# Segment maxima a turn ahead of their products, and scores' row one-hots three sets ahead

**Trace summary.** The page is one execution under the profiler, slowest core; times in us unless marked ns, Lnnn a source line. Parts: engine busy times, 40 slices in busy tenths (PEclk is TensorE's granted clock), DMA queues, the critical chain, the costliest instruction groups (busy, mean ns, idle before and its releaser), DMA issues. The chain is left out here.

```text
span 10349.3 us, 308524 instructions
## 1 busy us (share of the span) xinstructions
PE 8097.8 (78%) x93825; PEld 6641.3 (64%) x93826; DVE 8014.5 (77%) x16711; ACT 4511.3 (44%) x9126; POOL 1392.5 (13%) x1711
## 2 busy tenths in 40 slices
PE   2335668858887557999967997998999779579996
PEld 0232226747776447999965665447999756378886
DVE  4997778979998666666668997777888777878887
ACT  0220002246664115666644443886777556333333
POOL 0110002200000004666630000000000012100000
PEclk7555555579998558999988998999999889799998
DMA  2000004524443112333326886884555300000000
GB/s 56 0 4 11 5 5 152 181 93 161 162 161 124 37 37 102 124 122 122 125 71 213 274 271 215 291 291 139 144 143 145 102 6 6 3 4 3 3 3 14
DMA packets 613604, 1067.61 MB, mean 103 GB/s; under 512 B 121042, under 2 KB 266713, under 8 KB 607126
## 3 DMA queue, kind: packets, MB, share of 16 engines
q1 hardware_dynamic: 489510, 892.28, 27.2%
q10 hardware_dynamic: 113040, 161.93, 4.2%
q0 software_dynamic: 10976, 12.53, 0.4%
HBM read 870.64 MB, written 195.84 MB: 103 GB/s over the span
## 5 line engine op out<-in xcount | busy, mean ns | idle before, releaser
L2583 POOL TENSOR_TENSOR acc<-acc,m_sum 128x544 f32<-128x544 f32 (+1 forms) x637 | 810.7, 1273 | 1222.1 <-ACT m_sum L2550 1181.8
L2447 DVE TENSOR_TENSOR m_msg<-m_vps,m_msg 128x512 f32<-128x512 f32 (+1 forms) x637 | 427.5, 671 | 416.4 <-PE m_vps L2488 378.6
L2512 PE MATMUL m_sps<-m_msg,m_oh 128*128 128x136 f32 x4900 | 697.5, 286 | 0.0
L2919 PE MATMUL u_sps<-u_r,u_oh 128*128 128x129 f32 x4900 | 657.3, 276 | 29.0 <-ACT u_r L2875 29.0
L1545 ACT COPY sp_adj_x<-sp_aps_x 128x512 f32<-128x512 f32 (+1 forms) x637 | 362.4, 569 | 722.1 <-PE sp_aps_x L1516 722.1
L1532 PE MATMUL sp_out_x<-x,sp_adj_x 128*128 128x128 f32 x4802 | 671.5, 284 | 0.0
L2152 PE MATMUL s_qps<-q_parts,s_oht 128*128 128x128 bf16 x7203 | 511.8, 220 | 198.0 <-DVE s_oht L1599 146.0
L1516 PE MATMUL sp_aps_x<-sp_ohw_x,sp_oh_x 128*128 128x128 bf16 x7350 | 536.3, 221 | 166.5 <-DVE sp_ohw_x L1483 166.4
L2903 PE MATMUL u_zps<-fcs,u_a 128*128 128x128 f32 x4916 | 654.7, 276 | 7.3 <-ACT u_a L2868 7.3
L2919 PEld LDWEIGHTS u_sps<-u_r,u_oh 128*128 128x128 f32 x4900 | 598.4, 192 | 38.1 <-issue 38.1
L2512 PEld LDWEIGHTS m_sps<-m_msg,m_oh 128*128 128x128 f32 x4900 | 610.1, 191 | 0.0
(11 more groups left out here) (590 smaller groups left out, 19807.1 us busy)
## 6 DMA issues: line engine op xcount, KB each, us to landing
u_e<-e_tiles SPq DMA_DIRECT2D x591, 256.0 KB, 2.8
e_tiles<-t_es ACTq DMA_DIRECT2D x588, 256.0 KB, 4.2
g_e<-e_tiles SPq DMA_DIRECT2D x588, 256.0 KB, 4.5
s_rows<-bucket_rows SPq DMA_DIRECT2D x148, 768.0 KB, 4.1
m_rows<-bucket_rows SPq DMA_DIRECT2D x148, 768.0 KB, 4.1
bs_krow<-bucket_keys SPq DMA_DIRECT2D x50, 1600.0 KB, 6.9
t_rows<-bucket_rows SPq DMA_DIRECT2D x148, 384.0 KB, 5.2
s_rows<-bucket_rows SPq DMA_DIRECT2D x49, 896.0 KB, 5.0
```

The lines of the kernel that those rows point to most:

```text
L2447: nc.vector.tensor_tensor(m4[:, :, 0:D].rearrange("p j (h d) -> p j h d", h=H), vps[x][:, 0:n * D].rearrange("p (j h d) -> p j h d", j=n, ...
L2512: last = nc.tensor.matmul(sps[x][:, at:at + M], oh[x][:, j * P:(j + 1) * P], msg[x][:, j * M:(j + 1) * M], start=True, stop=True)
L2583: nc.gpsimd.tensor_tensor(at, at, sums[x][:, 0:n * M], ALU.add).then_inc(added, 1)
L2919: last = nc.tensor.matmul(sps[:, :], oh[x][:, j * P:(j + 1) * P], zr[x][:, j * D1:(j + 1) * D1], start=(q == 0 and j == 0), stop=(q == las ...
```

**Old kernel.**

| what | value |
|---|---|
| time, median of 3 runs | 10348.83 us (10348.62 to 10352.59) |
| the profiled execution: its time, its span | 10350.83 us, 10349.3 us |
| TensorE, VectorE, ScalarE, GpSimd busy over the span | 78%, 77%, 44%, 13% |
| mean granted TensorE clock | 0.839 of full speed |
| row one-hots of scores, first and last start | 2236.7 us, 3298.2 us |
| scans of maxima, first and last start | 3310.4 us, 3882.0 us |

**Task.**

```python
Q = relu(x @ query_kernel + query_bias)[row]
K = relu(x @ key_kernel + key_bias)[col]
Qh, Kh = Q.reshape(-1, 8, 16), K.reshape(-1, 8, 16)
att = sum(Qh * Kh, axis=-1)
smax = segment_max(att, row, num_segments=6250)
alpha = exp(att - smax[row]) / segment_sum(exp(att - smax[row]), row)[row]
out = segment_sum(Vh * alpha[:, :, None], row) + bias
x = layernorm(x + out)
```

**Change tried.** In `phase_scores` the one-hots are made three sets ahead in place of two. The return of a rows buffer to the load queue, which waits until the last one-hot from it is written, becomes a function of its own and is called after the sum of the set in place of before it. ScalarE's square no longer waits for the older user of the one-hot's buffer; only its last step does.

In `phase_maxima` window w+1 is scanned, turned back and split while TensorE works on the products of window w. The parts are cast into a new tile, `coming`, and VectorE copies them to `parts` once the products of w are done. One-hots are made for two sets at a time. Scores, mask and segment ends are loaded under separate waits. The overflow tile's maxima go to a PSUM tile of their own and are merged by GpSimd and a small VectorE maximum, and the block numbers are read into registers by GpSimd in place of VectorE. In the diff below, lines that the second function loses are left out; they stand in the listing above.

```diff
@@ -2016,7 +2016,7 @@
     X, O = Ring(NQ, 2), Ring(NQ, 3, True)
     k0 = max(X.uses)
     NP = len(B.pieces)
-    last_q = NQ - 1
+    last_q, AHEAD = NQ - 1, 3
     with ExitStack() as ctx:
         sb, ps, sem = scope(nc, ctx, k)
         buf = [sb(f"s_rows{n}", 2 * GE * (b - a), BF16) for n, (a, b) in enumerate(B.pieces)]
@@ -2104,6 +2104,9 @@
                         nc.vector.tensor_scalar(oht[r][:, 0:GE], row_of(0, q), k["iota1_p"][:, 0:1], None, ALU.is_equal).then_inc(oht_made[r], 1)
                     else:
                         row_hots(nc, k, B, oht[r], buf[n], q).then_inc(oht_made[r], 1)
+
+                def give_back(w, q):
+                    n, r = piece_of(B, q), O.slot(q)
                     if q + 1 == B.pieces[n][1]:
                         dve.wait_ge(oht_made[r], O.before(w, q) + 1)
                         here = [p for p in shared if p < B.pieces[n][1]]
@@ -2114,8 +2117,10 @@
                 def first_hots(q):
                     dve.wait_ge(rows_in[0], 16)
                     row_hots(nc, k, B, oht[O.slot(q)], buf[0], q).then_inc(oht_made[O.slot(q)], 1)
-                first_hots(0)
-                first_hots(1)
+                for q in range(AHEAD):
+                    first_hots(q)
+                for q in range(AHEAD):
+                    give_back(0, q)
                 with dve.Fori(0, nw) as w:
                     half = (w & 1) * (NT * H)
                     dve.wait_ge(att_stored, w * 32 + 32)
@@ -2125,14 +2130,13 @@
                         dve.wait_ge(k_made[x], X.before(w, q) + (1 + k0))
                         dve.wait_ge(summed[x], X.before(w, q) + 1)
                         nc.vector.tensor_tensor(prod[x][:, 0:B.held(q) * D], qs[x][:, 0:B.held(q) * D], kps[x][:, 0:B.held(q) * D], ALU.mult).then_inc(prod_made[x], 1)
-                        if q + 2 < NQ:
-                            hots(w, q + 2)
-                        else:
-                            hots(w + 1, q + 2 - NQ)
+                        wp, p = (w, q + AHEAD) if q + AHEAD < NQ else (w + 1, q + AHEAD - NQ)
+                        hots(wp, p)
                         dve.wait_ge(prod_made[x], X.before(w, q) + 2)
                         n = B.held(q)
                         nc.vector.tensor_reduce(att[:, bass.ds(half, NT * H)].rearrange("p (j q h) -> p q j h", j=G, h=H)[:, q, 0:n],
                                                 prod[x][:, 0:n * D].rearrange("p (j h d) -> p j h d", j=n, d=HD), AX, ALU.add).then_inc(summed[x], 1)
+                        give_back(wp, p)
             @block.tensor
             def _(pe):
@@ -2168,18 +2172,18 @@
                 with act.Fori(0, B.windows(act, s)) as w:
                     for q in range(NQ):
                         x = X.slot(q)
-                        p, n = q + 2, w * len(shared)
+                        p, n = q + AHEAD, w * len(shared)
                         if p in shared:
-                            back, user = O.user_before(p)
                             act.wait_ge(rows_in[piece_of(B, p)], w * 16 + 16)
-                            act.wait_ge(k_made[X.slot(user)], X.before(w, user) + (1 + k0 + back * X.uses[X.slot(user)]))
                             act.wait_ge(act_made, n + (shared.index(p) + 1))
                             nc.scalar.activation(far[:, :], row_of(1, p), ACT.Square, bias=minus[:, 0:1]).then_inc(far_made, 1)
                         act.wait_ge(q_made[x], X.before(w, q) + 1)
                         act.wait_ge(prod_made[x], X.before(w, q) + 1)
                         nc.scalar.copy(qs[x][:, 0:B.held(q) * D], qps[x][:, 0:B.held(q) * D]).then_inc(q_copied[x], 1)
                         if p in shared:
+                            back, user = O.user_before(p)
                             act.wait_ge(far_made, n + shared.index(p) + 1)
+                            act.wait_ge(k_made[X.slot(user)], X.before(w, user) + (1 + k0 + back * X.uses[X.slot(user)]))
                             nc.scalar.activation(oht[O.slot(p)][:, GE:], far[:, :], ACT.Relu, bias=1.0, scale=-1.0).then_inc(act_made, 1)
@@ -2188,131 +2192,204 @@
...
+    W, HQ, S = NT * H, NQ * H, s.NB * H
+    twos = [range(q, min(q + 2, NQ)) for q in range(0, NQ, 2)]
+    last = len(twos) - 1
+    R = Ring(len(twos), 3, True)
+    r_last = R.slot(last)
...
+        rest, parts, coming = sb("x_rest", W), sb("x_parts", 3 * W, BF16), sb("x_coming", 3 * W, BF16)
+        oh = [sb(f"x_oh{r}", 2 * GE, BF16) for r in range(R.size)]
+        held, extra, larger = sb("x_held", OV * H), sb("x_extra", OV * H), sb("x_larger", OV * H)
         tps, bps, mps = ps("x_tps", GE), ps("x_bps", W), ps("x_mps", W)
...
+        eps = ps("x_eps", OV * H)
...
+                def load_att(n, w):
                     sp.wait_ge(turned, n + 1)
...
+                def load(n, w):
+                    half = n & 1
+                    load_att(n, w)
+                    sp.wait_ge(scanned, n + 1)
+                    sp.sem_inc(go, 1)
                     sp.dma_start(mask[:, bass.ds(half * GE, GE)],
                                  B.mask[bass.ds(w, 1), :].rearrange("o (q x) -> (o q) x", x=GE).unsqueeze(1).broadcast_to([NQ, H, GE])
...
+                                 ).then_inc(mask_in, 16)
+                    sp.wait_ge(free, n + 1)
+                    sp.sem_inc(go, 1)
+                    sp.dma_start(ends[:, bass.ds(half * NT, NT)], B.ends[bass.ds(w * P, P), :]).then_inc(ends_in, 16)
+                    sp.wait_ge(mask_in, n * 16 + 16)
+                    sp.wait_ge(ends_in, n * 16 + 16)
                     sp.sem_inc(go, 1)
...
             @block.tensor
             def _(pe):
...
+                nw = B.windows(pe, s)
+                pe.sem_inc(scanned, 2)
                 pe.sem_inc(turned, 1)
                 pe.sem_inc(split, 1)
                 def turn(w):
                     pe.wait_ge(att_in, w * 32 + 32)
...
+                    pe.wait_ge(scanned, w + 2)
                     for j in range(G):
...
+                        end = nc.tensor.transpose(tps[0:HQ, j * P:(j + 1) * P], att[:, j * HQ:(j + 1) * HQ], k["ident"][:, :])
+                    end.then_inc(turned, 1)
+                def turn_back(w):
+                    pe.wait_ge(scanned, w + 3)
                     pe.wait_ge(split, w * 5 + 1)
                     for j in range(G):
...
+                        end = nc.tensor.transpose(bps[:, j * HQ:(j + 1) * HQ], run[:, j * P:(j + 1) * P], k["ident"][0:HQ, 0:HQ])
+                    end.then_inc(back, 1)
+                turn(0)
+                turn_back(0)
+                turn(1)
+                with pe.Fori(0, nw) as w:
+                    pe.wait_ge(moved, w + 1)
+                    pe.wait_ge(maxed, w + 1)
+                    pe.wait_ge(extra_set, w + 1)
+                    for d, sets in enumerate(twos):
+                        r = R.slot(d)
+                        pe.wait_ge(oh_made[r], R.before(w, d) + 1)
+                        for q in sets:
+                            for j in range(B.held(q)):
+                                t = q * G + j
+                                into = mps[:, t * H:(t + 1) * H] if t < s.NB else eps[:, (t - s.NB) * H:(t - s.NB + 1) * H]
+                                for c in range(3):
+                                    end = nc.tensor.matmul(into, of_pair(oh[r][:, :], P, t - sets[0] * G),
+                                                           parts[:, c * W + (j * NQ + q) * H:c * W + (j * NQ + q + 1) * H], start=(c == 0), stop=(c == 2))
+                        end.then_inc(used[r], 1)
+                        if d == 1:
+                            turn_back(w + 1)
+                            turn(w + 2)
             @block.vector
             def _(dve):
+                nw = B.windows(dve, s)
...
                 dve.sem_inc(maxed, 1)
...
                 def scan(w):
                     half = w & 1
...
+                    dve.wait_ge(mask_in, w * 16 + 16)
                     dve.wait_ge(turned, w + 2)
                     dve.wait_ge(back, w + 1)
                     nc.vector.tensor_tensor_scan(run[:, :], mask[:, half * GE:(half + 1) * GE] if isinstance(w, int) else mask[:, bass.ds(half * GE, GE)],
                                                  tps[0:HQ, :], 0.0, ALU.mult, ALU.max).then_inc(scanned, 1)
+                def lessen(w, c):
+                    dve.wait_ge(split, w * 5 + (2 + 2 * c))
+                    nc.vector.tensor_tensor(rest[:, :], rest[:, :] if c else bps[:, :], coming[:, c * W:(c + 1) * W], ALU.subtract).then_inc(split, 1)
+                def move(w):
+                    dve.wait_ge(split, w * 5 + 6)
+                    nc.vector.tensor_copy(parts[:, :], coming[:, :]).then_inc(moved, 1)
+                def hot(w, d):
+                    r, n, at = R.slot(d), sum(B.held(q) for q in twos[d]), twos[d][0] * G
+                    if d == 0:
+                        dve.wait_ge(ends_in, w * 16 + 16)
+                    dve.wait_ge(used[r], R.before(w, d) + 1)
```

(117 more changed lines are left out.)

**Effect.** New time over old: 0.9775, so faster.

The changed kernel takes 10120.07 us (10118.34 to 10125.77, four runs) against 10350.71 us: a ratio of 0.9775, 95% interval 0.9762 to 0.9788. The time falls by about 230 us and lies inside the range that was given, 15 us from its upper end.

A forecast was written before the change was run, and what follows sets the result against it. Scores were taken as bound by VectorE, maxima by a chain and not by an engine. The sum was 10348.8 - 87 (scores) - 177 (maxima), about 10085 us, with 10040 to 10135 us as the range.

The forecast's parts named there:

- that term: Maxima: a window falls from 11.92 to 8.3 us, 3.6 us off 49 times, 177 us in all.
- Its loop: Maxima: products, copy of the parts, maximum and signals follow one another, about 6.3 + 0.6 + 0.6 + 0.5, or 8.0 us.
- Its reason: Maxima: scanning and splitting a turn ahead takes the split off the chain that bounds the window; 177 us off.
- the products' wait: Maxima: in a window of 11.92 us TensorE's products start after 4.56 us of waiting for the third part.
- the moved return: Scores: returning the rows buffer after the sum ends its 196 waits for the one-hot just issued, 68.5 us in all.
- the 87 forecast for the return and the third set together: Scores: nearly all of 68.5 us at the sums and 20.7 us at the window starts goes, 87 us.
- The third set ahead: Scores: with a set more in hand for TensorE, VectorE's 20.7 us of waits for keys' products at 49 window starts go.
- The danger that the prediction named: Scores: a fuller TensorE gets a half clock, 16 us more on each of 49 windows, near 10960 us; slower: 0.02.
- the later stages: Stages after maxima: nothing in them changes, so no time was added or taken off.

**Why the prediction was right, and where it was not.**

**The main cause of the measured outcome.** Maxima gave 169 of the 232 us by which the span fell. A window there (one block's edges, 49 in all) went from 11.92 to 8.18 us, on average from 11.78 to 8.19. Most of it is the end of two delays on VectorE that lay side by side in each window, a late mask and register reads: with both removed and the order of before kept, the scans span 448.2 us in place of 571.6, 123 of the 171 us that the whole change takes off them. The prediction said 8.3 us a window and 177 us; in size that term held. Its loop closed about as said, with 6.1 us of TensorE and 1.89 us of waiting against 6.3 and 1.7; but for 0.72 us of that wait VectorE was still making one-hots, so it is VectorE's stream that closes the window.

**Its reason was not needed for the larger part.** The prediction put the gain to scanning and splitting a window ahead, which takes the split off the way to the products. The two delays of the window before, and what stood behind them, in order of time:

```profile
3608.88 0.76 DVE L889 TENSOR_TENSOR x_oh<-iota,x_ends 128x512 bf16<-128x512 bf16 x2 [1.15 <-issue]
3609.56 0.58 DVE L2290 TENSOR_TENSOR x_rest<-x_bps,x_part 128x416 f32<-128x416 f32 x1
...
3610.75 1.22 DVE L2273 TENSOR_TENSOR_SCAN x_run<-x_mask,x_tps 104x512 f32<-104x512 f32 x1 [0.61 <-DMA x_mask<-bucket_mask]
3611.89 0.56 DVE L2293 TENSOR_TENSOR x_rest<-x_rest,x_part 128x416 f32<-128x416 f32 x1
```

VectorE's first subtraction stood behind register reads (the 1.15 us of issue, time in which the profile shows nothing that the engine waited for) and one-hots, and its scan waited for a mask that was loaded only after an earlier window's last one-hot. The second subtraction stood behind both, so removing one left the other: with scores and mask loaded earlier and nothing else changed the scans span 22 us less, with the reads of the block numbers and the merge of the overflow tile left out they span no less (574.0 us). The 123 us came with both edits at once; up to 19 us of them, an estimate, may be the merge that this kernel leaves out. Adding the turn ahead, the paired one-hots and GpSimd's merge brought the last 47 us. The step that failed is the reading of the products' wait as the split's own length: 2.57 us of an average window (11.78 to 9.21) went without a change of the order. What the turn ahead gives with the late mask and the reads still in place is not shown. It could hide part of the same delays, but by an estimate from the traces not the whole: VectorE's 7.3 us of work in a window and the 1.65 us a window by which its issue gaps shrank without the reads make about 8.9 us, above the 8.18 measured.

**Scores: the moved return was mis-sized.** The prediction took the 68.5 us that the sum waited for a one-hot just issued. With the return moved behind the sum alone, scores fell by 89 us. The wait costs the idle time and also the overlap of neighbours: from one-hot to sum 0.70 us with it, 0.26 without, 0.44 us on each of 196 returns. The Trainium skill, page "VectorE: DVE Perf Modes", section "The DRAIN you can't avoid", says that the next op does not start until the pipe of the one ahead is empty, and that a next op which is not held starts earlier; the trace agrees, with a sum starting 0.26 us after the start of a one-hot of 0.35 us. That 89 us are close to the 87 forecast for the return and the third set together is luck.

**Scores: the third set ahead failed.** The prediction said that TensorE, with a set more in hand, would end the 20.7 us that VectorE waited for the keys at the window starts. These waits became 43.7 us, and scores gave 57 us in place of 87. The changed kernel with two sets ahead took 10098.32 us (ratio 0.9741 to the kernel before, against 0.9775 for the change), and its scores 32 us less. With three sets VectorE's own step from window to window took 0.55 us, more than the 0.38 that it had waited for the keys; that is 27 of the 43.7 us in 49 windows. The rest came with the clock. Sets 12 and 0 share a buffer: TensorE ran ahead of VectorE, stood 1.64 us for that buffer, and in every third window its clock then fell to the lower level (0.53 over 3.6 us). The Trainium skill, page "TensorE: Matmul & The Clock Gate", section "Part 1: The HAM clock gate (the "warmup" mystery)", says that the gate sets the clock by how busy the array has been, to half or to full rate; the trace agrees where the fall follows a standstill (0.53, and 1.00 a few microseconds on), but two of three windows with the same standstill kept 1.00. With a buffer of its own for set 12 the clock stays at 1.00, and scores take 22 us less, still 10 more than with two sets ahead. Some 8 of these are the longer step of VectorE, 0.55 us against 0.38; its cause stays open. The danger that the prediction named, a clock cut to half because TensorE is fuller in scores, is not what happened: with two sets ahead TensorE is busy 285.93 of 300 us, against 262.08 before, at a clock of 1.00.

**The errors added up.** Maxima came out 8 us under their term and scores 30 us under theirs. The other stretches fell by 6 us, 4 of them in the later stages, which were said to stay as they were. So the time, 10120 us, lies 35 us above the forecast of 10085.

**What to carry to other kernels.**

When two delays end at the same instruction, removing either can show little (here 22 us and none, against 123 for both): try both together before calling one harmless, and look at what each edit alone turns into a wait. A wait of an in-order engine for its own last instruction is cheapest behind the next long instruction, and its price is the distance of the starts, not the idle time beside it (0.44 us here, where 0.35 us were shown as idle). Before making a producer run further ahead, check that the buffers after it let it; if they don't, it may only gather its idle time into one piece, as TensorE did here.

**What the runs showed that was not expected.**

In scores of the changed kernel TensorE stood 1.64 us at the starts of two windows that follow each other (to 2808.64 and to 2829.97), and its clock fell from 1.00 to 0.53 behind the first and not behind the second. The falls keep to a pattern: every third window has one, 15 in all, 61.4 us apart. What sets the pattern stays open. In maxima the clock was at 0.50 all along, with TensorE busy 160 of 300 us before and 223 of 300 after; filling it by 40% more did not raise it.
